# A fused vision-text layer: front and loads reordered, one pair's keys turned by the matmul, one PSUM sum for both halves of the splits

**Profiler page.** How to read it: one execution, slowest core, us unless ns; L and a number is a source line. 1 busy time by engine, 2 the same in 40 slices (tenths; PEclk the granted TensorE clock), 3 DMA queues, 4 the chain that set the end, 5 groups by cost and what they waited for, 6 DMA issues and landing times.

```text
span 881.4 us, 16291 instructions
## 1 busy us (share of the span) xinstructions
PE 844.7 (96%) x5430; PEld 393.3 (45%) x5430; DVE 662.8 (75%) x1609; ACT 593.0 (67%) x901; POOL 527.6 (60%) x481
## 2 busy tenths in 40 slices
PE   7899999999999988999999999999999999999997
PEld 3677777777778765222222222222232222222222
DVE  5867676565576797988878887888778887777775
ACT  2342433245542484989897989798979897888784
POOL 0457474445365645666866695669566866576553
PEclk8999999999999998899999999999999999999999
DMA  9700002000000089998878887988799989789773
GB/s 242 257 1 2 1 2 77 2 1 1 1 2 16 16 143 215 274 269 247 276 227 267 247 279 222 266 259 258 218 279 253 271 259 257 245 247 299 246 257 101
DMA packets 90116, 154.28 MB, mean 175 GB/s; under 512 B 30329, under 2 KB 56377, under 8 KB 89644
## 3 DMA queue, kind: packets, MB, share of 16 engines
q1 hardware_dynamic: 90034, 153.25, 59.2%
HBM read 138.96 MB, written 15.83 MB: 176 GB/s over the span
## 4 chain that ended last, share of the span: by engine, by line
PE 75%; ACT 10%; DVE 5%; DMA 4%; issue 3%; SPq 2%; POOL 1%; DVEq 0%; POOLq 0%; ACTq 0%
PE ps L932 17%; PE ps L868 17%; PE ps L908 5%; PE ps L518 5%; PE ps L541 4%; PE ps L618 3%; PE ps L526 3%; DMA wbc<-w_rows 2%; PE ps L551 2%; PE ps L609 2%; ACT ring L1275 2%; PE ps L587 2%; PE ps L697 1%; ACT L1153 1%; PE ps L666 1%
## 5 line engine op out<-in xcount | busy, mean ns | idle before, releaser
L1983 POOL TENSOR_TENSOR ring<-ring,wbc 128x512 f32<-128x512 f32 x192 | 245.2, 1278 | 143.9 <-ACT ring L1284 131.1
L1765 DVE TENSOR_TENSOR ring<-ps,ring 128x1024 f32<-128x1024 f32 x192 | 234.7, 1223 | 76.6 <-PE ps L908 55.5
L868 PE MATMUL ps<-zst,w1st 99*128 99x512 bf16 x768 | 212.9, 388 | 15.8 <-ACT ring L1275 9.8
L932 PE MATMUL ps<-ring,w2cur 128*32 128x512 f32 x1536 | 204.6, 606 | 0.0
L1275 ACT ACTIVATE ring<-ps 128x1024 f32<-128x1024 f32 x192 | 196.9, 1025 | 9.2 <-PE ps L868 9.1
L1286 ACT ACTIVATE ps<-ps 128x512 f32<-128x512 f32 x192 | 113.1, 589 | 54.0 <-PE ps L868 53.9
L1768 DVE TENSOR_TENSOR ring<-ps,wbc 128x512 f32<-128x512 f32 x192 | 130.9, 682 | 1.2 <-DMA wbc<-w_rows 0.5
L868 PEld LDWEIGHTS ps<-zst,w1st 99*128 99x128 bf16 x768 | 61.5, 98 | 137.0 <-issue 39.2
L1284 ACT ACTIVATE ring<-ps 128x512 f32<-128x512 f32 x192 | 116.6, 607 | 1.5 <-PE ps L868 1.5
L1831 POOL TENSOR_TENSOR s2q<-s2q,rope 128x768 f32<-128x768 f32 x24 | 43.1, 1817 | 87.9 <-ACT s2q L1078 87.9
L908 PEld LDWEIGHTS ps<-wst,sel 32*128 32x128 bf16 x384 | 18.1, 91 | 150.2 <-DVE ring L1765 93.5
(11 more groups left out here) (196 smaller groups left out, 1291.8 us busy)
## 6 DMA issues: line engine op xcount, KB each, us to landing
wbc<-w_rows SPq DMA_DIRECT2D x192, 512.0 KB, 5.5
w2cur<-in_w SPq DMA_DIRECT2D x48, 256.0 KB, 4.7
zst<-z_parts SPq DMA_DIRECT2D x72, 64.0 KB, 4.9
w_parts<-wp SPq DMA_DIRECT2D x69, 64.0 KB, 3.2
w1st<-w_parts SPq DMA_DIRECT2D x12, 256.0 KB
wst<-w_parts SPq DMA_DIRECT2D x24, 128.0 KB, 4.1
z_parts<-zp SPq DMA_DIRECT2D x6, 384.0 KB, 5.6
wst<-w_parts SPq DMA_DIRECT2D x24, 96.0 KB, 4.0
```

The costliest lines, as they stand in the source:

```text
L868: return pe.matmul(bank(to), w1st[0:99, 4 * a + j, col:col + P], zst[0:99, (i // 2) % 2, j, :], start=True, stop=True)
L932: mm = pe.matmul(bank(YBANK, 0, 512, 32 * j, 32 * j + 32), w2cur[:, n, j, :], ring[:, (4 * g + j) % RING, :], start=False, stop=(n == 7 an ...
L1765: dve.tensor_tensor(v, ps[:, WBANK * 512:WBANK * 512 + 1024], v, ALU.mult).then_inc(s["duo_done"], 1)
L1983: pool.tensor_tensor(ring[:, slot, :], ring[:, slot, :], wbc[:, g % 4, 1, :], ALU.mult).then_inc(s["tri_done"], 1)
```

**Timings so far.**

| | before |
|---|---|
| median of three runs | 883.0 us |
| profiled execution | 883.18 us |
| its span | 881.4 us |
| TensorE matmul busy | 844.7 us (96%) |
| VectorE busy | 662.8 us (75%) |
| ScalarE busy | 593.0 us (67%) |
| GpSimd busy | 527.6 us (60%) |
| mean granted TensorE clock | 0.985 |
| first and last first-layer matmul of the loop | 344.9 and 869.6 us |

**Task.**

```
h = concat(tokens(x, curve, proj_w, proj_b), txt)            # B=4, T=768, D=192
h = h + attention(layernorm(h))     # 6 heads of 128, xPos rotation of Q and K,
                                    # causal decay mask, group norm, silu gate, Wo
xf = layernorm(h)                   # 3072 rows
z = einsum('nd,sdr->nsr', xf, P)                # S=8 splits, R=16
scores = einsum('nsr,smr->nsm', z, C)           # M=64 experts each
topv, topi = top_k(scores, 4);  w = softmax(topv)
hid = gelu(einsum('nsr,nskrh->nskh', z, W1[topi]) + b1[topi])      # H=32
yl = einsum('nskh,nskhr->nskr', hid, W2[topi]) + b2[topi]
comb = einsum('nskr,nsk->nsr', yl, w)           # 3072 x 128
h = h + gelu(comb @ G1 + g1b) @ G2 + g2b        # G=64
```

**Patch.** In the front, the first square root and the next tiles' statistics come earlier, the statistics of the other tiles are spread out and their variances move into pair 1, and some filler matmuls are added. Pair 5's keys are computed with the feature dimension on partitions, as the queries are, so that they need no transpose and no copy; their half swap is done by ScalarE and their sine product by GpSimd. Ahead of the loop the first transfers are issued in another order. In the loop the weights `w2` and `b2` of the second half of the splits fill columns 16 to 31 where the first half fills 0 to 15, both halves sum in one PSUM bank, that bank is copied once a block, and the output layer uses one matmul for each half of the rows. The z projection of later blocks is issued in two groups in place of one. The diff is cut: allocations, semaphore numbers that only shift, and host tables are left out.

```diff
@@ -412,18 +423,20 @@
             sp.dma_start(b2w[:, :, :], t["b2"]).then_inc(s["ld_late"], 16)
             load_w2(0, 0)
             load_w2(0, 1)
-            for g in range(4):
-                spread(g)
+            spread(0)
             sp.wait_ge(s["yg_t"], 2)
             load_ones(0)
             sp.wait_ge(s["st_z"], 16)
             load_z(0)
+            spread(1)
             sp.wait_ge(s["yg_t"], 4)
             sp.wait_ge(s["zeroed"], 16)
             load_gates(0)
+            spread(2)
+            spread(3)
             load_w1(sp, 1)
             load_ones(1)
-            finals = ((g1[:, :, :], t["g1"]), (g1b[0:GH, 0:1], t["g1b"]), (g1b[GH:P, 0:1], t["g1b"]),
+            finals = ((g1[:, :], t["g1"]), (g1b[0:GH, 0:1], t["g1b"]), (g1b[GH:P, 0:1], t["g1b"]),
                       (g2[0:GH, :], t["g2"][0:GH, :]), (g2[GH:P, :], t["g2"][0:GH, :]))
             for g in range(GROUPS):
                 i, n = divmod(g, 8)
...
@@ -497,8 +510,11 @@
             keep_warm(2, 7)
             pe.wait_ge(s["ld_wblk"], 16 * 2)
             turn_pix(0)
+            keep_warm(1, 7, 128)
             image(0, 0)
+            keep_warm(2, 7, 128)
             turn_pix(1)
+            keep_warm(1, 6, 128)
             image(1, 0)
             image(0, 1)
             image(1, 1)
...
@@ -536,25 +552,44 @@
                 pe.wait_ge(s["xn_e"], k + 1)
                 if k > 0:
                     pe.wait_ge(s["g_out" if half else "v_out"], 2 * k)
+                both_tiles(k, half, 0)
+
+            def both_tiles(k, half, col):
+
                 for e in range(3 * half, 3 * half + 3):
                     at = query_block(e)
-                    pe.matmul(ps[:, at:at + 2 * P], wcat[:, 0, e * P:e * P + P],
+                    pe.matmul(ps[:, at:at + 2 * P], wcat[:, 0, col + e * P:col + e * P + P],
                               xnT[:, k % 2, 0:2, :].rearrange("p x n -> p (x n)"),
                               start=(at % 512 == 0 or e == 3), stop=False, skip_group_check=True)
 
             def query_rests(k):
+
+                both_rests(k, 0).then_inc(s["q_full"], 1)
+
+            def both_rests(k, col):
 
                 for n in range(3):
                     for half in range(2):
                         e = 3 * half + n
                         at = query_block(e)
-                        mm = pe.matmul(ps[:, at:at + 2 * P], wcat[D2 * half:D2 * half + D2, 1, e * P:e * P + P],
+                        mm = pe.matmul(ps[:, at:at + 2 * P], wcat[D2 * half:D2 * half + D2, 1, col + e * P:col + e * P + P],
                                        xnT[D2 * half:D2 * half + D2, k % 2, 2:4, :].rearrange("p x n -> p (x n)"),
                                        start=False, stop=True, skip_group_check=True)
-                mm.then_inc(s["q_full"], 1)
+                return mm
+
+            def turned_keys(k):
+
+                pe.wait_ge(s["rq"], 2 * k + 2)
+                both_tiles(k, 0, QK)
+                pe.wait_ge(s["sq"], 2 * k + 2)
+                both_tiles(k, 1, QK)
+                both_rests(k, QK).then_inc(s["k_full"], 1)
 
             def keys(k):
 
+                if not plain(k):
+                    turned_keys(k)
+                    return
                 if k == 0:
                     pe.wait_ge(s["ld_k"], 16 * 3)
                 for x in range(2):
...
@@ -572,7 +607,9 @@
                     pe.wait_ge(s["rq"], 2)
                     pe.wait_ge(s["sq"], 2)
                 else:
-                    pe.wait_ge(s["rk"], 2 * k + 1)
+                    pe.wait_ge(s["rk"], 2 * k + (1 if plain(k) else 2))
+                if not plain(k):
+                    pe.wait_ge(s["sk"], 2)
                 for x in range(2):
                     whole(x, k, x, 2 * QK, HV)
                 rest(0, 1, k, 2 * QK, HV).then_inc(s["v_full"], 1)
...
@@ -596,12 +633,14 @@
 
             def turn(k, x):
 
+                if not plain(k):
+                    return
                 pe.wait_ge(s["ak"], 2 * k + x + 1)
                 if x == 0 and k > 0:
                     pe.wait_ge(s["o_out"], 2 * k)
                     pe.wait_ge(s["st_out"], sums_before(k))
                 if x == 1:
-                    pe.wait_ge(s["kept"], 2 * k + 1)
+                    pe.wait_ge(s["kept"], turns_before(k) + 1)
                     if 0 < k < CH:
                         pe.wait_ge(s["flip_s"], 2 * k)
                 for e in range(H):
...
@@ -611,11 +650,18 @@
 
             def heads(k, x):
 
-                pe.wait_ge(s["kept"], 2 * k + 2)
+                if plain(k):
+                    pe.wait_ge(s["kept"], turns_before(k) + 2)
+                else:
+                    pe.wait_ge(s["ak"], 2 * k + 2)
+                    pe.wait_ge(s["o_out"], 2 * k)
+                    pe.wait_ge(s["st_out"], sums_before(k))
+                    if k < CH:
+                        pe.wait_ge(s["flip_s"], 2 * k)
                 pe.wait_ge(s["aq"], 2 * k + 2)
                 for e in range(H):
                     col = 4 * 512 + (x * H + e) * P
-                    mm = pe.matmul(ps[:, col:col + P], kT[:, x, e, :], qT[:, e // 3, e % 3 * 2 + x, :], start=True, stop=True)
+                    mm = pe.matmul(ps[:, col:col + P], kT[:, x, e, :] if plain(k) else kT[:, e // 3, e % 3 * 2 + x, :], qT[:, e // 3, e % 3 * 2 + x, :], start=True, stop=True)
                 mm.then_inc(s["sc"], 1)
 
             def flipped_sums(k, x):
...
@@ -707,11 +753,19 @@
                     mm = pe.transpose(bank(to, 256 + x * P, 256 + x * P + P, 0, D2), x2[:, n, P:D], ident[:, :])
                 mm.then_inc(s["x2_t"], 1)
 
-            def project_z(blk, to):
+            def project_whole(blk, to):
 
                 pe.wait_ge(s["x2_e"], 2 * blk + 2)
                 pe.matmul(bank(to), pw[:, 0, :], x2T[:, 0, :], start=True, stop=False)
+
+            def project_rest(to):
+
                 pe.matmul(bank(to), pw[0:D2, 1, :], x2T[0:D2, 1, :], start=False, stop=True).then_inc(s["z_s"], 1)
+
+            def project_z(blk, to):
+
+                project_whole(blk, to)
+                project_rest(to)
 
             def scores(tile, to):
 
@@ -726,6 +780,7 @@
                 mm.then_inc(s["t_full"], 1)
 
             xn_turn(0)
+            keep_warm(2, 4, 128)
             pe.wait_ge(s["image"], 4)
             pe.wait_ge(s["ld_q"], 16 * 3)
             for k in range(PAIRS):
...
@@ -919,31 +974,30 @@
                 if n == 0 and kt == 0:
 
                     pe.wait_ge(s["wT_done"], 4 * blk + 4)
-                    if g > 0:
-                        pe.wait_ge(s["y_kept"], g // 16)
+                    if a == 0 and blk > 0:
+                        pe.wait_ge(s["y_kept"], blk)
                     rows = wT_odd if blk % 2 else wT_even
                     for j in range(4):
                         pe.matmul(bank(YBANK, 0, 512, 32 * j, 32 * j + 32), b2w[:, 4 * a + j, :],
-                                  rows[:, 2 * a + j // 2, :], start=True, stop=False, skip_group_check=True)
+                                  rows[:, 2 * a + j // 2, :], start=(a == 0), stop=False, skip_group_check=True)
                 pe.wait_ge(s["duo_done"], g + 1)
                 pe.wait_ge(s["two_done"], g + 1)
                 pe.wait_ge(s["tri_done"], g + 1)
                 for j in range(4):
                     mm = pe.matmul(bank(YBANK, 0, 512, 32 * j, 32 * j + 32), w2cur[:, n, j, :],
                                    ring[:, (4 * g + j) % RING, :],
-                                   start=False, stop=(n == 7 and kt == 1), skip_group_check=True)
+                                   start=False, stop=(n == 7 and kt == 1 and a == 1), skip_group_check=True)
                 mm.then_inc(s["second_done"], 1)
 
             def first_final(blk, to):
 
                 if blk == 0:
                     pe.wait_ge(s["ld_final"], 16 * 5)
-                pe.wait_ge(s["y_kept"], 2 * blk + 2)
-                for a in range(2):
-                    for half in range(2):
-                        mm = pe.matmul(bank(to, 0, 2 * P, GH * half, GH * half + GH), g1[:, a, :],
-                                       ysum[:, (2 * blk + a) % 4, half * 2 * P:half * 2 * P + 2 * P],
-                                       start=(a == 0), stop=(a == 1), skip_group_check=True)
+                pe.wait_ge(s["y_kept"], blk + 1)
+                for half in range(2):
+                    mm = pe.matmul(bank(to, 0, 2 * P, GH * half, GH * half + GH), g1[:, :],
+                                   ysum[:, blk % 2, half * 2 * P:half * 2 * P + 2 * P],
+                                   start=True, stop=True, skip_group_check=True)
                 mm.then_inc(s["u_full"], 1)
 
             def second_final(blk, half, to):
...
@@ -973,7 +1027,9 @@
                         pe.wait_ge(s["x2_e"], 2 * later + 1)
                         turn_x2(2 * later + 1, PBANK)
                     if n == 2:
-                        project_z(later, PBANK)
```

(166 more changed lines are left out.)

2 lines of the change are left out of this document (removed).

**After the run.** The kernel needs nearly the same time, 0.44% less.

The changed kernel takes 879.44 us (median of 20 runs, 877.06 to 884.54) against 883.84 us before (20 runs): a ratio of 0.9956, with a 95% interval of 0.994 to 0.9973. It is faster by 4.4 us, or 0.4%, where 15.5 us were forecast. The two profiled executions have spans of 876.7 and 881.4 us, so they differ by nearly the same amount and can be compared step by step.

A forecast was written before the change was run, and what follows sets the result against it. TensorE was taken to bound the kernel nearly everywhere. Front 4.5, pair 5 1.5, start of the loop 5 and loop 4.5 sum to 15.5 us, from 883 to 867.5; predicted 868 us, 860 to 877 in 8 of 10 cases.

The forecast's parts named there:

- What bounds the kernel: Whole kernel: TensorE bounds it nearly everywhere, its matmuls busy for 96% of the span.
- The split z projection and six bank copies fewer: Loop: six copies of ysum fewer on a nearly full ScalarE, and z projected in two groups, together gain 2 us.
- Start of the loop: Ahead of the loop: issuing zst and wst earlier removes TensorE's waits, 3.5 us, plus 1.5 us of clock.
- The clock's part: Start of the loop: TensorE, at 0.57 of full clock after its waits, gains 1.5 us of clock.
- Front: Before the loop: 3 us from moved variances, 1.5 us from the earlier root, 2 us of clock, less pair 1's 2 us.
- The 2 us that pair 1 was to give back: Front, pair 1: the variances and the root between its rotations cost 2 us.
- Pair 5: Pair 5's keys: 12 transposes fewer save 1.7 us, GpSimd and ScalarE take new work in free time; counted 1.5 us.
- Output layer: Loop: the output layer's 48 records become 24, half of 6.5 us, but column halves overlap; gain 2.5 us.
- The way to a slower kernel: Front, pair 5 and early loop: stalls, with the front still bound by loads, give about 893 us; slower by over 1%: 0.03.
- Its three stalls: Variances stall pair 1's keys 6 us, pair 5's keys wait another 4, later spreads starve groups 1 to 3 another 4.

**Why the prediction was wrong.**

The main cause of the small gain is the split of the z projection over two groups, which the prediction booked as part of a 2 us gain. With both z matmuls and ScalarE's copies put back in one group, and all else of the change kept, the kernel took 871.5 us in place of 879.4 us; with the split alone added to the kernel before, that one went from 884.3 to 890.4 us. A second step failed by nearly as much: the start of the loop was to give 5 us and gave none. Of the 11 us that are missing, the profiled executions put 6.7 us on the split and the bank copies, which were counted together, and 6.2 us on the start of the loop; the rest are smaller differences both ways.

In what follows the lead is how much earlier the changed kernel reaches the same point than the kernel before, each in its profiled execution. Step by step:

- **What bounds the kernel.** "TensorE bounds this kernel nearly everywhere" was the premise, from 96% busy. It is true of the average and false where the loss arose. In nine groups of the loop, one in sixteen, ScalarE runs the exponentials between two table loads, 3.7 us, and TensorE already waited 1.5 us for it there before the change. When z of blocks 3 to 5 is made, the change put 1.2 us of z copies directly in front, and made them wait 1.78 us for a second z matmul that stands behind the b2 matmuls and a group of second matmuls. Two groups took 11.76 us in place of 10.49 us.
- **The split z projection and six bank copies fewer, 2 us gained.** This is the step that failed. The split was booked as a gain with no price, and cost 5.5 us between the profiled executions with and without it: 3 x 1.27 us of longer steps, and 1.7 us because TensorE's clock fell to 0.50 in two of the three blocks, after 2.83 us without work. The execution of the changed kernel lost 4.6 us of its lead over the three blocks; three executions of other kernels with the split lost 5.5 to 7.8 us there, as the clock fell for longer or more often. With both z matmuls early and only ScalarE's copies left late, the kernel took 875.3 us, the two groups took 11.06 us, and 3.6 of the 5.5 us stayed in the trace, so both halves of the split cost. The bank copies did gain, but only 0.8 us: each saved 0.34 to 0.38 us, and the next group, which is bound by ScalarE's exponentials, took 0.21 to 0.27 us of that back.
- **Start of the loop, 5 us, of which 1.5 us from the clock.** This step failed too. The two waits (2.5 and 1.4 us) did go, and the lead grew from 6.1 us ahead of the loop to 10.5 us at group 4. But the step overlooked that the transfers themselves were full: from 334 to 362 us the DMA engines are at 0.92 or more of their time in both kernels' profiles, and the second half's first-layer weights pass at 125 to 141 GB/s ahead of all later gate rows. VectorE then waited 4.1 us for the gate rows of groups 4 to 7, and by group 12 the lead was down to 4.9 us. With the old order of transfers put back the loop started 3.3 us later and was as far ahead at group 12 (5.1 us); with those weights left out nothing was lost there, the lead stayed at 11.3 us, and the kernel took 875.4 us. The clock's part did not come either: it was at half for 10 us before the change (347 to 357 us), and after it for about as long in two parts (342.1 to 348.8 us and 362.6 to 365.8 us). That varies: in the execution with z in one piece, the same program up to that point, it stayed full until 359.9 us and was at half for 3.3 us.
- **Front, 4.5 us net.** Right in kind and close in size, in part by luck. Pair 0's scores start 5.4 us sooner (40.41 us against 45.80 us), with the values' wait of 2.24 us gone and the clock at 1.00 in place of 0.75 from 22 to 30 us; 6.5 us were counted for this. The 2 us that pair 1 was to give back were 0.3 us: the variances took 2.0 us on VectorE and TensorE waited 0.4 us. The two errors offset each other, and pair 1's scores start 5.1 us sooner (62.05 us against 67.18 us).
- **Pair 5, 1.5 us.** It brought 0.95 us: the lead at the scores goes from 5.14 us ahead of it to 6.09 us after it. The transposes did save 1.7 us of TensorE's work (18.5 us in place of 20.2 us). ScalarE's new half swaps made the values wait 0.3 us; the rest of the difference is not traced.
- **Output layer, 2.5 us.** The mechanism was right: the group in which it runs takes 3.23 us in place of 3.66 us, five times 0.43 us in the loop, 2.2 us.
- **The way to a slower kernel, 893 us.** Its three stalls add up to 14 us, which from 883 us makes 897 us, so 893 us takes some gain into account that is not named. None of the three came so. Gate rows did come late, but those of groups 4 to 7 and not of groups 1 to 3; the split, which did cost time, was not among them.

The sum of the profiled executions: 5.1 + 1.0 us from the front and pair 5, 1.2 us lost again by group 12, then 5.5 us lost to the split against 2.2 us from the output layer, 0.8 us from the bank copies and 2.1 us in groups 138 to 159, of which 1.5 us was a low clock in that one execution of the kernel before: 4.5 us, where the spans differ by 4.7 us.

**What to carry to other kernels.**

An engine that is busy for 96% of the time on average can still wait for another one in a particular group, and a change there is priced by that group's chain, here by what ScalarE has to do between two GELUs that TensorE waits for. A transfer that is issued earlier gained nothing here in the end, because the DMA engines were at 0.92 or more of their time: in such a stretch look for the volume, and ask what the order pushes back. Work that is cut in two so as to fill TensorE more evenly moves its consumers too: see what stands next to the place they move to.

**What the runs showed of the hardware.**

- A wait of TensorE of 2.05 us (with only ScalarE's copies of z late) or 2.83 us (in the changed kernel) could be followed by a stretch at half clock, and in the same program it was in some blocks and not in others. After the same step of 8.75 or 8.76 us from group 35 to 36, group 37 took 1.91 us in the changed kernel, 2.75 us in the kernel before with the split added, and 3.48 us in the changed kernel without the second half's first-layer weights. With z in one piece TensorE's wait at that place was 1.5 us, and none of the three was followed by a low clock.
- A table load on ScalarE takes 1.28 us, and the next instruction starts 0.01 us behind it (531.85 + 1.28, then 533.14). The Trainium skill, "ScalarE: Activation LUTs", in the section "What ACT_TABLE_LOAD costs", gives about 1283 ns for the load, which the trace shows, and about 1380 ns of drain on top. Here no such gap stands on either side of it (the copy in front ends at 531.83, and the load starts at 531.85), and by the measurement a switch costs 1.3 us.
- While the second half's first-layer weights passed, in transfers that write 16 partitions each and three that write one, the DMA engines were at 1.03 to 1.09 of their time and moved 125 to 141 GB/s; with these transfers left out the same engines, at 0.97, moved 308 GB/s.
